# A graph network on one core: moving the second tile's marks, and giving VectorE all the gathered blocks to normalise

### Which function is being tuned?

```python
def _mlp(x, w1, b1, w2, b2):
    return jax.nn.relu(x @ w1 + b1) @ w2 + b2
h = jnp.maximum(_layernorm(x, axis=-1), 0.0)
rel_inputs = jnp.concatenate([h[src], h[dst], edge_attr_128], axis=-1)
rel_effects = _mlp(rel_inputs, re_w1, re_b1, re_w2, re_b2)
agg = jax.ops.segment_sum(rel_effects, dst, num_segments=50000)
out = x + _mlp(jnp.concatenate([h, agg], axis=-1), ea_w1, ea_b1, ea_w2, ea_b2)
```

### Which lines change?

In `joint_step` of VectorE, the marks of the second tile come after three low parts of the hidden layer and the two low parts of the first tile's next inputs, where they stood right behind the first tile's marks. From edge group 4 on, VectorE normalises all four gathered blocks, and ScalarE's call in its joint step is gone.

```diff
         def dve_blocks(e):
-            return T - 2 if e <= FIRST else T - 1
+            return T - 2 if e <= FIRST else T
...
                 hidden_turned(1, j, turn + 1, 0)
-                if e + 1 < EG:
-                    normalise_edges(e + 1)
                 hidden_turned(1, j, turn + 1, 1)
...
                 mark(1, j + 1)
-                mark(2, j + 1)
                 low_hidden(1, j)
                 low_hidden(2, j, range(0, 1))
                 low_nodes(1, j + 1)
+                mark(2, j + 1)
                 low_hidden(2, j, range(1, C))
```

### What does the profiler show before the change?

One profiled execution on the slowest core, in us unless ns is written; L12 is line 12 of the kernel. 1 busy time (PEld: TensorE's weight loads), 2 busy tenths in 40 slices (PEclk: granted clock), 3 DMA queues, 4 the chain that ended last, 5 costly groups with the idle time before them and its releaser, 6 DMA issues.

```text
span 968.1 us, 19559 instructions
## 1 busy us (share of the span) xinstructions
PE 888.8 (92%) x5458; PEld 740.9 (77%) x5458; DVE 816.8 (84%) x2247; ACT 723.6 (75%) x1482; POOL 471.0 (49%) x502
## 2 busy tenths in 40 slices
PE   4898999899999999989998999899999989999987
PEld 3777878777878778877887777777777878778865
DVE  6879978888888889788888878888988889799775
ACT  1686877788788778867877786788688768868765
POOL 7764555455455446545554554455445545544000
PEclk8999999999999999999999999999999999999999
DMA  7265566466656646655664566466656656665453
GB/s 218 91 167 174 187 192 212 151 192 202 200 179 196 216 154 204 214 172 176 194 222 151 191 196 202 151 194 207 191 176 195 211 160 193 197 202 177 146 167 109
DMA packets 128213, 177.40 MB, mean 183 GB/s; under 512 B 19681, under 2 KB 71649, under 8 KB 128097
## 3 DMA queue, kind: packets, MB, share of 16 engines
q1 hardware_dynamic: 115552, 150.36, 48.1%
q0 software_dynamic: 12544, 25.72, 10.4%
HBM read 130.54 MB, written 45.46 MB: 182 GB/s over the span
## 4 chain that ended last, share of the span: by engine, by line
DVE 37%; DMA 29%; SPq 16%; issue 8%; ACT 7%; PE 3%; DVEq 0%; ACTq 0%
DMA win<-rel_rows 16%; SPq L331 15%; DMA rel_rows<-rel_row 12%; DVE hid_lo L949 11%; DVE lo L925 6%; DVE rel_row L958 4%; DVE rest L954 3%; DVE hot L974 3%; ACT rel_row L709 3%; ACT rel_row L713 3%; DVE rel L942 3%; DVE lo L936 2%; DVE lo L931 2%; PE l_ps L571 1%; DMA b2e<-in_L_gnn_re_b 1%
## 5 line engine op out<-in xcount | busy, mean ns | idle before, releaser
L441 POOL DMA_INDIRECT gath<-in_x,src_all x196 | 212.1, 1082 | 52.5 <-issue 36.8
L441 POOL DMA_INDIRECT gath<-in_x,dst_all x196 | 191.4, 977 | 61.2 <-issue 61.2
L457 POOL TENSOR_TENSOR ea_lo<-ea_in,ea_hi 128x512 fp32r<-128x512 f32 x45 | 58.3, 1296 | 308.7 <-ACT ea_hi L688 305.9
L709 ACT ACTIVATE rel_row<-rel 128x512 bf16<-128x512 f32 x49 | 30.9, 632 | 183.6 <-DVE rel L942 183.5
L738 ACT ACTIVATE h<-xin,shift,rs 128x128 f32<-128x128 f32 x392 | 165.7, 483 | 0.0
L974 DVE SCALAR_TENSOR_TENSOR hot<-node_no,win 128x512 bf16<-128x512 f32 x98 | 67.6, 690 | 109.3 <-DMA win<-rel_rows 109.0
L571 PE MATMUL l_ps<-hi,w1n_hi 128*128 128x512 f32 x392 | 155.0, 395 | 1.1 <-ACT hid L724 1.1
L571 PE MATMUL l_ps<-hi,w1n_lo 128*128 128x512 f32 x392 | 155.0, 395 | 0.0
L724 ACT ACTIVATE hid<-l_ps,b1n 128x512 f32<-128x512 f32 x196 | 131.7, 672 | 4.0 <-PE l_ps L576 3.7
L949 DVE TENSOR_TENSOR hid_lo<-hid,hid_hi 128x512 fp32r<-128x512 f32 x196 | 127.2, 687 | 7.3 <-ACT hid_hi L730 7.3
L594 PE MATMUL l_ps<-hid_hi,w2n_hi 128*128 128x512 f32 x196 | 86.8, 443 | 49.3 <-DVE rel L942 49.3
(11 more groups left out here) (106 smaller groups left out, 1905.8 us busy)
## 6 DMA issues: line engine op xcount, KB each, us to landing
win<-rel_rows SPq DMA_DIRECT2D x392, 98.0 KB
xin<-in_x_tiles SPq DMA_DIRECT2D x98, 256.0 KB, 5.8
xt<-in_x_turned SPq DMA_DIRECT2D x98, 256.0 KB, 4.9
out<-res SPq DMA_DIRECT2D x98, 256.0 KB, 2.7
rel_rows<-rel_row SPq DMA_DIRECT2D x49, 392.0 KB, 2.4
ea_in<-in_ea_t SPq DMA_DIRECT2D x49, 256.0 KB
gath<-in_x,src_all POOLq DMA_INDIRECT x196, 4.5
gath<-in_x,dst_all POOLq DMA_INDIRECT x196, 5.0
```

What stands on the lines that cost most here:

```text
L441: nc.gpsimd.indirect_dma_start(gath[b][:, s, k, :], None, x, bass.IndirectOffsetOnAxis(ap=idx[:, e * T + k:e * T + k + 1], axis=0)).then_i ...
```

### What were the times without the change?

| | before |
|---|---|
| median of 3 runs | 966.27 us (964.48 to 966.34) |
| the profiled execution's own time | 969.94 us |
| its span | 968.1 us |
| TensorE busy | 888.8 us (92%) |
| VectorE busy | 816.8 us (84%) |
| ScalarE busy | 723.6 us (75%) |
| GpSimd busy | 471.0 us (49%) |
| DMA, mean rate | 183 GB/s |
| chain that ended last, by engine | DVE 37%, DMA 29%, SPq 16%, issue 8%, ACT 7%, PE 3% |

### What was predicted before the run?

The prediction took TensorE to set the pace after the change: of its 49 us of wait over 46 joint steps (floor near 917 us), some four fifths, 41 us, would come back, giving 925 us, 8 times in 10 between 914 and 944.

### What happened to the run time?

The changed kernel takes 903.99 us (median of 3 runs, 903.92 to 906.68) against 966.27 us.

A forecast was written before the change was run, and what follows sets the result against it.

The forecast's parts named there:

- which wait would go: TensorE, second tile's second layer: nearly all its waiting is for VectorE's edge results, 46.0 us, as VectorE stands at the marks.
- the low parts put ahead of the second marks: VectorE, before the second tile's marks: five low parts take about 3.1 us, as long as the longest window wait, 3.0 us.
- TensorE would then set the pace: Joint steps: VectorE's net gain, at most 1.63 us a step, exceeds TensorE's loss of 1.07 us, so TensorE becomes the limit.
- too dear on the way: the normalising: VectorE, before the first marks: two more normalisings cost 0.54 us a step, partly free.
- VectorE's gain in waiting: VectorE at the marks: 2.17 us a step of window waits, less 0.54, nets at most 1.63 us.
- 0.51 us of idle time: VectorE before the first marks, in the step shown: idle time that makes part of the added normalising free.
- its case for the other side: VectorE's wait only moves to the first marks and normalising lengthens each step: 24 us, about 990 us; slower 0.05.
- the term for what TensorE loses: TensorE, second tile's second layer: waiting for edge results costs 46.0 us between 100 and 900 us, 1.07 us a step.
- a floor of 917 us: Whole kernel: all of TensorE's wait over 46 joint steps, 49 us, comes back, leaving near 917 us.
- the fifth taken off: Joint steps: only some four fifths, 41 us, come back, since low parts wait for ScalarE's high parts and some steps come late.

### Why the direction was right and the size too small

**The cause of the 62.3 us.** The kernel went from 966.27 to 903.99 us because the second tile's marks no longer hold VectorE up until the second window has landed. Before, a step's edge results were stored, the store released the next windows, and VectorE waited for the windows ahead of the next edge results: a loop of 18.97 us a step, in which the second tile's second layer, on TensorE, waited for those results. With the marks moved alone, and the normalising left as it was, the kernel took 905.56 us. With the marks where they had been, but windows loaded from rows that wait for no store (which leaves the sums over edges out), it took 906.22 us. Both ways of relieving the loop give the same step of 17.53 us, in which TensorE has next to no gap (its products are busy 750.00 and 749.85 of the 750 us from 100 to 850 us, against 705.51 before).

**Right: which wait would go.** The prediction said that the low parts put ahead of the second marks last long enough for the window to land. Between 100 and 850 us VectorE's wait fell from 86.8 us to nothing at the second marks (from 90.2 to 2.9 us at all marks), and TensorE's wait for the edge results, 43.6 us before, is gone from the list of waits. It also said that TensorE would then set the pace, and it does: with 23 us of products left out of the changed kernel, the time falls to 892.56 us. Only half of the 23 us came off; the chain of that kernel runs mostly through VectorE (63%, TensorE 14%), which seems to set the pace there at some 17.2 us a step.

**Right in its end, too dear on the way: the normalising.** The prediction charged VectorE 0.54 us a step for two more normalisings, took it off VectorE's gain in waiting, and let a part of it be free at the first marks, where its step showed 0.51 us of idle time; in its case for the other side the kernel was 24 us slower for it. The charge did not enter the forecast. The normalising moved alone gave 972.79 us against 972.78 us of before in the same comparison: no difference beyond the noise of 0.3%, since VectorE did the work in time that it had spent waiting. That was at the second marks (86.8 us between 100 and 850 us before, 68.7 with the normalising moved); the first marks had only 3.4 us in all of these 750 us, so the 0.51 us that the prediction read in one step were not typical. In the changed kernel it is hidden too, since TensorE is the slower of the two: with it the kernel took 903.92 to 906.68 us, without it 903.90 to 906.11 us.

**Wrong: the term for what TensorE loses.** The prediction took the idle time in front of TensorE's products, 46.0 us between 100 and 900 us, or 1.07 us a step by its count of 43 steps, as all that could come back: 49 us in 46 steps, and so a floor of 917 us. A joint step in fact became 1.39 us shorter. The same list of waits of the kernel before, 100 to 900 us, has two rows for this wait, of the weight loads (PEld) and of the products (PE):

```profile
PEld l_ps L594 <- DVE rel L942: 52.9, 40, 1.7
PE l_ps L594 <- DVE rel L942: 46.0, 40, 1.5
```

800 us hold 800 / 18.97 = 42.2 steps, so the two rows are 1.25 and 1.09 us a step. The first is what was lost. It is seen between the start of the window sums and the start of the second layer behind them, in a step of before:

```profile
489.31 0.83 PE L536 MATMUL agg_ps<-hot,win 128*128 128x128 bf16 x12
490.63 0.50 PE L594 MATMUL l_ps<-hid_hi,w2n_hi 128*128 128x512 f32 x1 [0.48 <-DVE rel L942]
```

And in one of after, where nothing is waited for:

```profile
318.75 0.83 PE L536 MATMUL agg_ps<-hot,win 128*128 128x128 bf16 x12
319.39 0.48 PE L594 MATMUL l_ps<-hid_hi,w2n_hi 128*128 128x512 f32 x1
```

Start to start it is 1.32 us before and 0.64 us after: 0.68 us lost, where the row of before shows 0.48 us idle. The sums are given 0.83 us of busy time, but when there is no wait the next product starts 0.64 us after their start, over their end. So 0.2 us of each wait lay inside busy time. Over all 46 joint steps this distance went from 1.90 to 0.65 us in the mean, 1.25 us, as the row of the weight loads says; 46 times that is 57 us of the 62.6 us. The other 5 us are spread over the rest of the steps, some 3 us of them over the two second layers; why these got shorter is not shown.

The Trainium skill (Perfetto Trace Analysis, Identifying the Most-Contended Engine) says that matmul busy time is no good measure of how close TensorE is to its limit, since matmuls are pipelined, and names the busy share of the weight loads as one of two measures to take instead. This trace agrees. The two stretches from 100 to 850 us, first of before, then of after (columns: PE, PEld, DVE, ACT, POOL busy, granted clock, DMA share, GB/s):

```profile
100.00:850.00 750.00, 705.51 (x4362) 591.43 (x4361) 646.87 (x1779) 579.64 (x1190) 385.42 (x398) 1.00 0.61 190
```

```profile
100.00:850.00 750.00, 749.71 (x4712) 639.36 (x4711) 723.40 (x2004) 592.11 (x1196) 401.95 (x418) 1.00 0.65 204
```

The weight loads were busy 591.43 / 639.36 = 0.925 of what they are without waits, and the step went to 17.58 / 18.97 = 0.927. The products' busy time gives 705.51 / 749.71 = 0.941.

**Wrong: the fifth taken off.** The prediction held that only some four fifths of the wait would come back (41 of 49 us), as the low parts would have to wait for ScalarE's high parts and some steps would still come late. In the changed kernel all of it came back: from the window sums to the second layer it is 0.65 us in the mean of the joint steps, against 0.64 us in a step without a wait, and the weight loads are as busy from 100 to 850 us (639.36 us) as with the marks moved alone (639.95) or the windows freed from the store (640.04). The low part that waits for ScalarE waits 0.29 us in the step that was shown, and the edge results are still there in time.

### What carries over to other kernels?

Where an engine that runs in program order stands at a wait for a transfer, and the work behind it does not need that transfer but feeds the transfers of the next step, look for a loop from step to step: work moved ahead of the wait pays for the whole loop, and work added ahead of the wait costs nothing until the wait is used up. What TensorE can get back is read from the waits of its weight loads, or from start to start of two neighbours in a step with and without the wait, not from the idle time in front of its products. Before a discount is taken off such a gain, name the wait that would keep it: here the next limit, which by the chain is VectorE at 17.2 us, still lay under TensorE's 17.53 us a step.

### What did the runs show of the hardware that was not expected?

The busy time of products reaches over the start of the next one: twelve window sums are given 0.83 us, and the product behind them starts 0.64 us after the first of them where nothing is waited for. A TensorE that shows 94% busy (705.51 of 750 us) was therefore, by its weight loads (591.43 of 639.36 us), 7.5% away from its own pace, not 6%.
